# Gates multiplied in their PSUM bank from step 23, scans at other places, expert sums on TensorE

## What was changed

From step 23 on ScalarE writes the sigmoid back into the PSUM bank of the logits, VectorE multiplies from there, and TensorE may overwrite a bank only once the product is done; ScalarE no longer waits for a gate buffer. The two state scans of a step move behind the wait for `std1_done` and read their rate from PSUM. There are 17 chunks, the last two of 96 and 32 columns; six are scanned in the front, five between pairs, six after. The loads of own rows are queued ahead of the loads of x. Node batches are 24, 32, 32, 24 and 16 instead of 40, 40, 32 and 16, and their gathers wait for earlier groups of four. For the graph's pairs VectorE only multiplies by the gates; TensorE sums over experts and adds h, and ScalarE copies the sum out.

```diff
-SCHUNKS = COLS // SC
+SIZES = [SC] * (COLS // SC - 1) + [96, 32]
-NODE_BATCHES = [(0, 40), (40, 80), (80, 112), (112, 128)]
+NODE_BATCHES = [(0, 24), (24, 56), (56, 88), (88, 112), (112, 128)]
+PSUM_FROM = GRAPH_STEPS + 4
-EARLY_STEPS = 18
-SCAN_AFTER_STEP = {31: 0, 38: 1, 44: 2, 50: 3, 56: 4}
-SCAN_AFTER_PAIR = {1: 5, 9: 6, 17: 7, 25: 8, 33: 9, 41: 10}
+EARLY_STEPS = 17
+SCAN_AFTER_STEP = {31: 0, 37: 1, 43: 2, 49: 3, 54: 4, 59: 5}
+SCAN_AFTER_PAIR = {0: 6, 8: 7, 20: 8, 31: 9, 41: 10}
...
+        def gate_of(s, t):
+            return bank(1 + t % 3)[:, 0:CHUNK] if s >= PSUM_FROM else gate[t % 3]
...
             def gate_pair(s, i):
-                wait(pe, S["gate_done"], TILES * s + 2 * i - 1)
+                wait(pe, S["prod_done"] if s >= PSUM_FROM else S["gate_done"], TILES * s + 2 * i - 1)
...
             def sigmoids(s, first, last):
-                    wait(act, S["prod_done"], TILES * s + t - 2)
-                    a(gate[t % 3], bank(1 + t % 3)[:, 0:CHUNK], ACT.Sigmoid, bias=tb2[:, t // 2:t // 2 + 1])\
+                    if s < PSUM_FROM:
+                        wait(act, S["prod_done"], TILES * s + t - 2)
+                    a(gate_of(s, t), bank(1 + t % 3)[:, 0:CHUNK], ACT.Sigmoid, bias=tb2[:, t // 2:t // 2 + 1])\
...
-                    v.tensor_tensor(r3(prod[:, t, :]), tap_view(s, t), r3(gate[t % 3]), ALU.mult)\
+                    v.tensor_tensor(r3(prod[:, t, :]), tap_view(s, t), r3(gate_of(s, t)), ALU.mult)\
...
-                if j1 is not None:
+                if j1 is not None and s < PSUM_FROM:
                     v.drain()
-                    scan_states(j1, 0)
+                    scan_states(j1, 0, p_(3))
...
                 if j0 is not None:
                     dve.wait_ge(S["std1_done"], j0 + 1)
+                if s == PSUM_FROM:
+                    v.tensor_copy(rate_ps, p_(3))
+                if j1 is not None and s >= PSUM_FROM:
+                    v.drain()
+                    for z in range(2):
+                        scan_states(j1, z, rate_ps)
+                if j0 is not None:
                     v.tensor_tensor(u[j0 % 3], bank(5)[:, 0:CHUNK], std1, ALU.mult).then_inc(S["u_done"], 1)
...
# gate_fn: subtraction of the mean in one operation; gamma and the sum over heads before the wait for 1/std,
#          beta as its sum over heads (16 operations with a drain each -> 15, two of them on 4 columns, not 16)
...
# graph pairs, VectorE
-                    combine(OUT_PAIRS + hidx // 2, hidx % 2, yback[hidx % 4],
-                            g1[:, hidx * FF:(hidx + 1) * FF, :].rearrange("p j e -> p (j e)"), S["yb_read"])
+                    wait(dve, S["halves_summed"], hidx - 2)
+                    v.tensor_tensor(yb[hidx % 3].rearrange("p j e c -> p (j e) c"), ...)
+                    v.drain()
+                    v.nop().then_inc(S["halves_gated"], 1)
+                    v.nop().then_inc(S["yb_read"], 1)
...
# TensorE
+                for ee in range(EXPERTS):
+                    mm(o, ident[:, :], yb[hidx % 3][:, :, ee, :], start=ee == 0, stop=False)
+                mm(o, ident[:, :], hr[k % 2][:, z, :, :], start=False, stop=True).then_inc(S["halves_summed"], 1)
...
# ScalarE
+                    a(yo[k % 2][:, z, :, :].rearrange("p j c -> p (j c)"), bank(1 + hidx % 4)[:, 0:FF * CH], ACT.Copy)\
+                        .then_inc(S["halves_out"], 1)
```

More of the change, by code:

```diff
@@ L91, with gathered @@
 SC = 128
-SCHUNKS = COLS // SC
+SIZES = [SC] * (COLS // SC - 1) + [96, 32]
+SCHUNKS = len(SIZES)
+FROM = [sum(SIZES[:k]) for k in range(SCHUNKS)]
+assert sum(SIZES) == COLS
+def gathered(k):
+    return 16 * sum(SIZES[k % 2:k + 1:2])
 NO_EDGES = EDGES + P
@@ L102 @@
 GATE_BATCHES = [GRAPH_NODES, GRAPH_NODES + P * GK, NODES - P * GK]
-NODE_BATCHES = [(0, 40), (40, 80), (80, 112), (112, 128)]
-NB = 40
+NODE_BATCHES = [(0, 24), (24, 56), (56, 88), (88, 112), (112, 128)]
+NB = 32
 SORT_AT = 4
@@ L190, in build @@
         bet = sb("bet", [P, HE])
+        betsum = sb("betsum", [P, EXPERTS])
         ns = sb("ns", [P, COLS])
@@ L230, in build @@
         rowbase = sb("rowbase", [P, 1])
-        ARENA = 26000
+        ARENA = 28056
         arena = sb("arena", [P, ARENA])
@@ L288, in build @@
         yT = [carve([2, NT]) for n in range(2)]
-        yb = carve([FF, EXPERTS, CH])
+        yb = [carve([FF, EXPERTS, CH]) for n in range(3)]
         yc = carve([FF, 2, CH])
@@ L299, in build @@
         r2 = carve([GK, EXPERTS - 1])
-        own = ring[0]
-        nrow = [ring_all[:, SC * TW + n * NB * RW:SC * TW + (n + 1) * NB * RW].rearrange("p (a b) -> p a b", b=RW)
-                for n in range(2)]
+        last_ring = (SCHUNKS - 1) % 2
+        own = ring[1 - last_ring]
+        nrow_at = [last_ring * SC * TW + n * NB * RW for n in range(2)]
+        nrow = [ring_all[:, n0:n0 + NB * RW].rearrange("p (a b) -> p a b", b=RW) for n0 in nrow_at]
         self_e = carve([P, HEADS])
@@ L331, in build @@
             expert_in th_in g_sq g_std g_e g_ex gt_ready gt_st ffx0 ffx1 ff0 ff1 out0 out1 hid_done hh_done s_done yT_done
-            y_done2 y_read y_copied yst0 yst1 yo_done rows_in nrow0 nrow1 node_used w_in w_ex
-            yin0 yin1 yin2 yin3 yb_read""".split()
+            y_done2 y_read y_copied yst0 yst1 yo_done rows_in nrow00 nrow01 nrow10 nrow11 node_used w_in w_ex
+            yin0 yin1 yin2 yin3 yb_read
+            halves_gated halves_summed halves_out""".split()
         S = {n: sem(n) for n in names}
@@ L346, in build @@
         yst = [S["yst0"], S["yst1"]]
-        nrows = [S["nrow0"], S["nrow1"]]
+        nrows = [[S["nrow00"], S["nrow01"]], [S["nrow10"], S["nrow11"]]]
         yin = [S[f"yin{n}"] for n in range(4)]
@@ L356, in build, with node_count @@
         off = bass.IndirectOffsetOnAxis
+        def node_count(n, half, upto):
+            return 16 * sum(j // GROUP % 2 == half for a, b in NODE_BATCHES[n % 2:n + 1:2] for j in range(a, min(b, upto)))
         def x_loads(s):
@@ L523, in load_raw @@
             def load_raw(k):
-                d(raw[k % 2][:, :, :].rearrange("p a b -> p (a b)"),
-                  adst_v[:, k * SC * HEADS:(k + 1) * SC * HEADS]).then_inc(raws[k % 2], 16)
+                cols = slice(FROM[k] * HEADS, (FROM[k] + SIZES[k]) * HEADS)
+                d(raw[k % 2][:, 0:SIZES[k], :].rearrange("p a b -> p (a b)"), adst_v[:, cols]).then_inc(raws[k % 2], 16)
             def scan_moves(k):
                 sp.wait_ge(S["scan_used"], k + 1)
-                d(partial_v[:, k * SC * RW:(k + 1) * SC * RW],
-                  res[k % 2][:, :, :].rearrange("p a b -> p (a b)")).then_inc(res_st[k % 2], 16)
+                d(partial_v[:, FROM[k] * RW:(FROM[k] + SIZES[k]) * RW],
+                  res[k % 2][:, 0:SIZES[k], :].rearrange("p a b -> p (a b)")).then_inc(res_st[k % 2], 16)
                 if k + 2 < SCHUNKS:
@@ L542, in _ @@
                     store_step(j)
[L543 to L546, removed]
                 if j is not None and 0 < j < GRAPH_STEPS:
@@ L551, in _ @@
                     sp.sem_inc(S["rows_ready"], 1)
+                if s + SLOTS < NSTEP:
+                    sp.wait_ge(S["prod_done"], TILES * (s + 1))
+                    load_rows(s + SLOTS)
+                search_moves(s)
                 if s == RAW_AT:
@@ L591, in store_out @@
                 n0 = pair_node(k)
-                sp.wait_ge(S["yo_done"], 2 * k + 2)
+                if k < OUT_PAIRS:
+                    sp.wait_ge(S["yo_done"], 2 * k + 2)
+                else:
+                    sp.wait_ge(S["halves_out"], 2 * (k - OUT_PAIRS) + 2)
                 d(out[n0:n0 + PAIR, :].rearrange("(z p j) c -> p z j c", z=2, j=FF), yo[k % 2]).then_inc(ost[k % 2], 16)
@@ L637, in _ @@
                         load_y(hidx + 4)
-                store_out(OUT_PAIRS + m)
-                if m + 2 < GRAPH_PAIRS:
-                    load_h(OUT_PAIRS + m + 2)
+                if m:
+                    store_out(OUT_PAIRS + m - 1)
+                    if m + 1 < GRAPH_PAIRS:
+                        load_h(OUT_PAIRS + m + 1)
+            store_out(PAIRS - 1)
             for q in range(2):
@@ L697, in group_landed, with node_group @@
                 return done[n // GROUP % 2]
+            def node_group(n, j):
+                half = j // GROUP % 2
+                if j % GROUP == 0:
+                    of = n if j - 2 * GROUP >= NODE_BATCHES[n][0] else n - 1
+                    if of >= 0:
+                        pool.wait_ge(nrows[of % 2][half], node_count(of, half, j - GROUP))
+                return nrows[n % 2][half]
             def gather_group(k, i):
@@ L702, in gather_group @@
                 if i % GROUP == 0 and i >= 2 * GROUP:
-                    pool.wait_ge(gath[k % 2][half], 16 * (k // 2 * SC // 2 + i // GROUP // 2 * GROUP))
+                    pool.wait_ge(gath[k % 2][half], (gathered(k) - 16 * SIZES[k]) // 2 + 16 * (i // GROUP // 2 * GROUP))
                 elif i % GROUP == 0 and k:
```

(130 more changed lines are left out.)

3 lines of the change are left out of this document (1 added, 2 removed).

## What the kernel has to compute

```
h   = relu(unfold(x) @ W1 + b1); s = sigmoid(h @ W2 + b2); h = (t * s) @ W3 + b3
h   = h + recurrence(layernorm(h))                     # scan over the tokens of an image
xn  = layernorm(h)
hg  = xn @ W_gat
e   = leaky_relu(a_src[src] + a_dst[dst])              # per edge
agg = softmax-weighted sum of hg[src] over the edges into dst  (+ a self loop)
g   = softmax of the top 2 of the mean over heads of layernorm(agg + b_gat)
out = h + sum_e g[e] * (gelu(xn @ W1[e] + b1[e]) @ W2[e] + b2[e])
```

## The kernel as it stood

| | before |
|---|---|
| median of 3 runs | 5575.85 us (5523.6 to 5593.3) |
| the profiled execution, own time | 5564.54 us |
| its span in the trace | 5562.6 us |
| TensorE busy | 1960.8 us, 35% |
| VectorE busy | 2298.9 us, 41% |
| ScalarE busy | 1168.8 us, 21% |
| GpSimd busy | 2421.6 us, 44% |

### Profiler output for the unedited kernel

One profiled execution on the slowest core, in us unless ns is written; L12 is line 12 of the kernel. 1 busy time (PEld: TensorE's weight loads), 2 busy tenths in 40 slices (PEclk: granted clock), 3 DMA queues, 4 the chain that ended last, 5 costly groups with the idle time before them and its releaser, 6 DMA issues.

```text
span 5562.6 us, 27660 instructions
## 1 busy us (share of the span) xinstructions
PE 1960.8 (35%) x7311; PEld 807.9 (15%) x7311; DVE 2298.9 (41%) x3931; ACT 1168.8 (21%) x1699; POOL 2421.6 (44%) x2473
## 2 busy tenths in 40 slices
PE   4221438494147182636351315151524334000000
PEld 1011213131012030212120102020211111000000
DVE  7989728383137181625446404040313010111237
ACT  2000215262024051414131203031312223000000
POOL 0000450537732607171625572626354452777571
PEclk9655669797568586868675657575757666555555
DMA  4000214142114132222213212021212112111023
GB/s 96 18 0 0 44 32 81 34 88 37 18 35 85 18 80 35 54 43 55 51 17 49 52 18 57 15 58 20 53 24 55 50 53 76 36 23 32 18 58 115
DMA packets 651776, 247.81 MB, mean 45 GB/s; under 512 B 552244, under 2 KB 632420, under 8 KB 649188
## 3 DMA queue, kind: packets, MB, share of 16 engines
q1 hardware_dynamic: 573700, 216.76, 16.7%
q0 software_dynamic: 77920, 29.29, 4.4%
HBM read 152.68 MB, written 91.71 MB: 44 GB/s over the span
## 4 chain that ended last, share of the span: by engine, by line
another core or an unknown queue 28%; PE 22%; issue 15%; DVE 15%; POOL 8%; DVEq 7%; ACT 3%; DMA 2%; SPq 1%; ACTq 0%; POOLq 0%
POOL ring L746 7%; DVE res L1234 4%; DVEq L1236 3%; PE ps L843 3%; PE ps L833 3%; PE ps L858 2%; PE ps L947 2%; DMA arena<-xnT 2%; PE ps L958 1%; DVE res L1548 1%; PE ps L969 1%; PE ps L884 1%; PE ps L892 1%; DVE msg L1536 1%
## 5 line engine op out<-in xcount | busy, mean ns | idle before, releaser
L746 POOL DMA_INDIRECT ring<-table,src_i x2048 | 2005.5, 979 | 1971.3 <-DVEq L1552 1321.3
L1560 DVE TENSOR_TENSOR arena<-arena 128x448 f32<-128x448 f32 x504 | 296.0, 620 | 588.7 <-issue 315.5
L1049 ACT ACTIVATE arena<-ps,tb 128x448 f32<-128x448 f32 x504 | 299.2, 631 | 658.3 <-remote 398.5
L947 PE MATMUL ps<-arena 64*128 64x512 f32 x800 | 251.7, 746 | 502.4 <-DMA arena<-xnT 238.9
L712 POOL DMA_INDIRECT ring<-keys_d,place x128 | 130.9, 1023 | 650.6 <-DVEq L1191 610.3
L1708 DVE TENSOR_TENSOR arena<-ps,arena 128x1024 f32<-128x1024 f32 x68 | 83.3, 1225 | 799.9 <-remote 520.8
L843 PE MATMUL ps<-arena,w 64*128 64x448 f32 x896 | 266.0, 674 | 407.4 <-issue 185.4
L969 PE MATMUL ps<-ident,arena 128*128 128x128 f32 x800 | 141.6, 329 | 627.9 <-issue 384.8
L858 PE MATMUL ps<-arena,w 128*64 128x448 f32 x896 | 215.1, 604 | 374.2 <-issue 374.2
L1129 ACT ACTIVATE arena<-ps,arena 128x1024 f32<-128x1024 f32 x200 | 215.2, 1115 | 393.1 <-remote 244.2
L723 POOL DMA_INDIRECT adst_d<-res,place x128 | 138.5, 1082 | 328.4 <-DVEq L1497 185.2
(11 more groups left out here) (332 smaller groups left out, 3511.6 us busy)
## 6 DMA issues: line engine op xcount, KB each, us to landing
arena<-in_x SPq DMA_DIRECT2D x304, 110.0 KB
ring<-table,src_i POOLq DMA_INDIRECT x2048
partial<-res SPq DMA_DIRECT2D x16, 1536.0 KB
arena<-in_x SPq DMA_DIRECT2D x160, 140.0 KB
outputs_d<-arena SPq DMA_DIRECT2D x32, 512.0 KB
arena<-outputs_d SPq DMA_DIRECT2D x32, 512.0 KB
arena<-xnT SPq DMA_DIRECT2D x100, 128.0 KB
arena<-h_tok SPq DMA_DIRECT2D x50, 256.0 KB
```

Source lines behind the costliest of these rows:

```text
L746: g.indirect_dma_start(out=ring[k % 2][:, j - k * SC, :], out_offset=None, in_=table[0:GRAPH_NODES, :], in_offset=off(ap=src_i[:, j:j + 1] ...
L947: m = mm(hid[ee % 2][:, z * NT:(z + 1) * NT], fw1[lower_upper(z), ee, :], xf[q][lower_upper(z), :], start=True, stop=True)
L1049: a(gate[t % 3], bank(1 + t % 3)[:, 0:CHUNK], ACT.Sigmoid, bias=tb2[:, t // 2:t // 2 + 1])\
L1560: v.tensor_tensor(r3(prod[:, t, :]), tap_view(s, t), r3(gate[t % 3]), ALU.mult)\
```

## Timing with the edit

The edit cost 4.6% of the run time.

The changed kernel takes 5813.92 us (median of 10 runs, 5778.19 to 5819.95) against 5560.72 us for the kernel before (10 runs): ratio 1.0455, 95% interval 1.0417 to 1.0492. It is 4.5% slower. The profiled execution spans 5792.0 us.

A forecast was written before the change was run, and what follows sets the result against it. It took TensorE to set the front's undisturbed step at 21.2 us and gather bursts to be nearly lost to steps. Sum: 5576 - 120 (bursts) + 35 (scans) - 58 (tail) = 5433, set at 5430 us, range 5220 to 5600 us.

The forecast's parts named there:

- Part of the 57 us of a burst back, 15 us in each of eight bursts, 120 us.: Front's gather bursts: one wait less per sigmoid recovers part of ScalarE's 57 us idle time, 120 us saved in all.
- Both scans between std1 and u, an estimated 1 us in each of 35 steps.: Front from step 23: state scans now stand between std1 and u, the recurrence's input, costing 35 us in all.
- TensorE tied to the product: Front: TensorE waits for each product; uncharged in the sum, 3 us per undisturbed step only in the slower outcome.
- The other side: Front: burst stalls stay, product wait and later u cost 3 us each in 35 steps, 210 us less 58; chance 0.13.
- Moving scans between front and pairs saves nothing by itself.: Scan places in front and between pairs: no saving from moving them, since a burst delays either.
- The tail, 58 us less.: Behind the gathers: last scan 15 us, combine halves 13 us, gate function and smaller first batch 30 us less.
- 43 us forecast for the combines, the gate function and the batches: Tail: ten combine halves save 13 us, shorter gate function and smaller first batch some 30 us more.
- The 15 us of the last scan: Tail: the last scan and its wait, covering 32 columns instead of 128, take some 15 us less.

## Looking back

### Why the prediction was wrong

Forecast were 5430 us and a faster kernel; measured were 5814 us and a kernel 4.5% slower. The main cause: from step 23 on the change moves the two state scans of a step behind VectorE's wait for `std1`. Their 4.3 us used to run while ScalarE made `std1`; now they follow it, and VectorE and then TensorE stand idle. VectorE has 18.0 us of work in an undisturbed step, before and after, but the step lasts 27.2 us and not 21.2 us. With the scans moved and the gates left in SBUF the kernel took 5716 us; with the gates in PSUM, TensorE tied to the product and the scans left where they were, 5663 us; with both undone and all the rest of the change kept, 5556 us, ratio 1.0005 to the kernel before.

- **"Part of the 57 us of a burst back, 15 us in each of eight bursts, 120 us."** This step failed. It read ScalarE's idle time ahead of the sigmoids, with no releaser to be seen, as something that one wait less would shorten. TensorE was behind it: in the burst that the forecast read, each of these waits ended as the semaphore of the gate matmul (`L843`) rose. In the four bursts of the front behind step 31, 122 to 160 matmuls pass, in some 165 us each, where an undisturbed step does 84 in 21.2 us. With the gates in PSUM alone three of the four pass 124 to 126 and one 88, so nothing came back; with both parts of the change each passes 88. Between the convolutions of steps 24 and 55 five steps fewer get through beside the bursts, which is 106 us lost in place of 120 us won. There are also six bursts in that stretch and not eight.
- **"Both scans between std1 and u, an estimated 1 us in each of 35 steps."** The right place, mis-sized: the wait for `std1` grew from 1.4 to 5.7 us a step, and the step grows by 4.7 to 6 us with this part alone, which costs 160 us (5716 against 5556 us) where 35 us were charged. The estimate counted the delay of `u` and not the idle time. The late `u` is not the reason: computed ahead of the scans it left the step at 27.2 us, because the rest of VectorE's program still stood behind the scans and TensorE waited for that. Undisturbed steps of this length were 20 and not 35.
- **TensorE tied to the product: nothing was charged for it in the sum.** Alone it costs 107 us (5663 against 5556 us), and 2.9 us in an undisturbed step (24.1 against 21.2 us). Two tiles go round matmul, sigmoid and product in 2.4 us; with the gates in SBUF TensorE comes to the next pair of tiles after 1.9 us, with other matmuls in between.
- **"The other side": 3 us a step for the product and 3 us for the late u, near 5730 us.** The 6 us a step came, and this outcome was given 0.13. In part that was luck: the late `u` was not what cost, 20 steps and not 35 were undisturbed, and the five steps lost in the bursts were not in it.
- **"Moving scans between front and pairs saves nothing by itself."** The runs agree: with the new places and everything else but the two parts, the ratio is 1.0005. The scan places alone were not tried.
- **The tail, 58 us less.** The traces show 11 us (323.4 to 312.6 us). Of the 43 us forecast for the combines, the gate function and the batches, 20 us were saved behind the last node row, but the node gathers took 10 us longer, for a reason that no run shows. The 15 us of the last scan did not come (29.8 and 29.6 us): its work fell by 13.6 us, but its wait for the last rows rose from 2.5 to 9.0 us and its other idle time from 4.9 to 11.8 us.

An operand in PSUM gave the product itself next to nothing: 618 ns against 620 ns for 128x448. The sigmoid is the one operation that gained, 605 ns into PSUM against 631 ns into SBUF. The Trainium skill, "PSUM — Partial Sum Buffer", section "Specifications (TRN2)", says that ScalarE writes faster to PSUM than to SBUF; the trace agrees.

The Trainium skill, "SBUF — State Buffer", section "SBUF: two separate sides", says that a VectorE operation with two SBUF inputs and a GpSimd operation that reads SBUF can shut each other out of a shared port. If the gathers are of that kind, an operand in PSUM would be worth something to them. Here a burst of 128 rows took 164 us before and 161 us after, so at most 3 us a burst came of it; with the scans moved and both inputs of the product in SBUF it took 162 us, so even these are not shown to come from PSUM.

### What to carry to other kernels

Independent work that stands ahead of a wait is free as long as the wait is longer than the work; behind the wait it is paid in full. Here 4.3 us of scans, moved behind a wait, made the step 4.7 to 6 us longer. So before moving work past a wait, read from the profile what the engine would do in the meantime, above all on an engine whose work fills most of the loop (here 18.0 of 21.2 us). And reusing a buffer in place joins producer and consumer in one round: count the round (matmul, sigmoid, product) against the time that the extra buffers hid.

### What the runs showed of the hardware

While GpSimd issues indirect DMAs, TensorE hardly advances: beside the 128 gathered rows of a burst, some 165 us, 122 to 160 matmuls pass in the kernel before, which does 84 in 21.2 us otherwise, and 88 in the kernel after. The mean granted clock in such a burst is 0.60, against 1.00 in an undisturbed step, but that accounts for less than a factor of two. The records of the matmuls don't show it, since they look finished: one in the expert part of the kernel before is shown as started 51 us before the semaphore that it raises was seen to rise (3459.9 and 3510.8 us), so ScalarE's wait for it appears without a releaser. The Trainium skill, "Perfetto Trace Analysis", section "Summary: the profiler window per engine type", says that the end of a TensorE instruction is estimated; the rise of that semaphore agrees with it. It is not the semaphore alone that is late: in the burst of the kernel after, TensorE's own next matmul (`L893`) is idle for 51.5 us without a releaser, beside ScalarE's 50.2 us.

The expert sums that the change gives to TensorE may meet the same: 163 matmuls pass in the 191 us of the node gathers, 158 in the 78 us after them. TensorE's idle time without a releaser ahead of the sums (`L1043`) is 104.9 us in the first stretch and 0.3 us in the second; but the gates also come in batches there, and 46.5 us were spent waiting for VectorE. Why the gathers hold TensorE up was not tried and stays open, as does why the two parts together pass only 88 matmuls in every burst, where the gates in PSUM alone do so in one of four and the moved scans alone pass 100 to 122.
